# Output by halves of the tokens, the routed sum on TensorE, five scaled pairs and earlier taps in a Mamba and experts layer

**Profiler page.** The page is one execution under the profiler, slowest core; times in us unless marked ns, Lnnn a source line. Parts: engine busy times, 40 slices in busy tenths (PEclk is TensorE's granted clock), DMA queues, the critical chain, the costliest instruction groups (busy, mean ns, idle before and its releaser), DMA issues.

```text
span 68.0 us, 1396 instructions; the slowest of 8 cores (66.8 to 68.0 us)
## 1 busy us (share of the span) xinstructions
PE 62.2 (91%) x370; PEld 50.8 (75%) x370; DVE 46.9 (69%) x134; ACT 37.4 (55%) x78; POOL 29.5 (43%) x43
## 2 busy tenths in 40 slices
PE   2999999999999999999999999999999997999700
PEld 0337686888677767789856859999999996999600
DVE  0001059888137999899998846588799879987950
ACT  0521489573997796789962455963120499830000
POOL 3400000000075787004938999999960007792000
PEclk9999999999999999999999999999999999999999
DMA  0594389999999200000000000000000000000002
GB/s 0 85 262 121 84 175 247 299 314 293 309 331 352 96 5 0 0 0 0 0 0 0 5 0 0 0 10 0 0 0 5 0 0 0 10 0 0 14 5 82
DMA packets 1947, 5.28 MB, mean 78 GB/s; under 512 B 336, under 2 KB 1104, under 8 KB 1552
## 3 DMA queue, kind: packets, MB, share of 16 engines
q1 hardware_dynamic: 1504, 4.89, 24.5%
q10 hardware_dynamic: 432, 0.26, 1.4%
HBM read 5.02 MB, written 0.13 MB: 76 GB/s over the span
## 4 chain that ended last, share of the span: by engine, by line
PE 59%; DVE 15%; issue 13%; ACT 5%; POOL 3%; DVEq 1%; POOLq 0%; ACTq 0%
PE bank L342 59%; ACT weighed L783 2%; POOL weighed L934 2%; DVE out_sb L1297 2%; DVE pair L1255 2%; DVE work L1280 2%; ACT work L806 2%; POOL routed L936 1%; DVE seg L1005 1%; DVE so_far L1303 1%; DVE out_sb L1305 1%; DVE out_sb L1311 1%; ACT sq L789 1%; DVEq L1157 0%; DVE decayed L1015 0%
## 5 line engine op out<-in xcount | busy, mean ns | idle before, releaser
L342 PE MATMUL bank<-warm 128*128 128x512 bf16 x32 | 10.2, 457 | 1.3 <-DVE warm L1075 1.3
L342 PE MATMUL bank<-w_down,work 128*128 128x128 f32 x72 | 9.3, 276 | 0.0
L342 PEld LDWEIGHTS bank<-w_down,work 128*128 128x128 f32 x72 | 8.6, 192 | 0.0
L342 PEld LDWEIGHTS bank<-warm 128*128 128x128 bf16 x32 | 3.5, 115 | 5.7 <-issue 3.8
L806 ACT ACTIVATE work<-bank 128x512 f32<-128x512 f32 x9 | 5.5, 619 | 4.1 <-PE bank L342 4.0
L902 POOL TENSOR_SCALAR A_neg<-A_pos 128x32 f32<-128x32 f32 x1 | 0.3, 294 | 16.5 <-ACT A_pos L746 16.5
L783 ACT ACTIVATE weighed<-bank,combs 128x128 f32<-128x128 f32 x16 | 4.8, 430 | 4.0 <-DVE combs L1274 4.0
L934 POOL TENSOR_TENSOR weighed<-weighed 128x512 f32<-128x512 f32 x3 | 3.8, 1282 | 6.6 <-ACT weighed L783 6.6
L920 POOL TENSOR_TENSOR w_gate_lo<-w_gate,w_gate_hi 128x384 fp32r<-128x384 f32 x6 | 6.1, 1010 | 1.5 <-DVE t_one L1142 1.5
L920 POOL TENSOR_TENSOR w_up_lo<-w_up,w_up_hi 128x384 fp32r<-128x384 f32 x6 | 6.7, 1113 | 0.0
L1280 DVE TENSOR_TENSOR work<-work,bank 128x512 f32<-128x512 f32 x9 | 6.1, 682 | 0.8 <-ACT work L806 0.4
(11 more groups left out here) (203 smaller groups left out, 154.4 us busy)
## 6 DMA issues: line engine op xcount, KB each, us to landing
w_gate<-w_gate_in SPq DMA_DIRECT2D x1, 1152.0 KB, 8.9
w_up<-w_up_in SPq DMA_DIRECT2D x1, 1152.0 KB, 11.9
w_down<-w_down_in SPq DMA_DIRECT2D x1, 1152.0 KB, 14.7
lates<-lates_in SPq DMA_DIRECT2D x1, 272.0 KB, 4.8
setup<-setup_in SPq DMA_DIRECT2D x1, 263.0 KB, 4.2
w_mod<-w_mod_in SPq DMA_DIRECT2D x1, 256.0 KB, 4.1
projs<-projs_in SPq DMA_DIRECT2D x1, 144.0 KB, 2.2
x_sb<-x ACTq DMA_DIRECT2D x1, 128.0 KB, 3.8
```

What stands on the lines that cost most here:

```text
L342: return nc.tensor.matmul(out, lhsT, rhs, start=start, stop=stop)
```

**Starting point.**

| what | value |
|---|---|
| median of 3 runs | 69.77 us (69.61 to 69.79) |
| profiled execution | 69.67 us, span 68.0 us on its slowest core (66.8 to 68.0) |
| granted TensorE clock, all cores | 0.992 to 1.0 of full speed |
| busy | PE 91%, PEld 75%, DVE 69%, ACT 55%, POOL 43% |
| chain that ended last | PE 59%, DVE 15%, issue 13%, ACT 5%, POOL 3% |
| end | last add ends at 65.69 us, the store is issued at 65.76 us, and the span ends at 68.0 us |

**Computes.**

```python
sa, ca, ga, sb, cb, gb = modulation from silu(c) @ wmod       # ga, gb: size at least 0.25
h = layernorm(x) * (1 + ca) + sa
x = x + ga * mamba(h)            # in_proj, conv of 4 taps, silu, x_proj, dt, scan over 16 states, out_proj
h = layernorm(x) * (1 + cb) + sb
# experts: 16 routed ones of width 128, and a shared one of width 256
scores = sigmoid(h @ router_w.T) # 4 groups, the best 2 are kept; the best 4 experts in them
combine = chosen scores / their sum * 2.5
y = einsum(silu(h @ gate_w[e]) * (h @ up_w[e]), down_w[e])
routed = einsum('etd,te->td', y, combine)
shared = (silu(h @ sh_gate) * (h @ sh_up)) @ sh_down
out = x + gb * (routed + shared)
```

**Patch.**

- The taps' matmuls are issued ahead of the modulation's, and two warm-up matmuls ahead of the norm's sums are dropped. One of the five ahead of the first gates is dropped, and the row of gb is made before them.
- The product of pair 3 comes behind the route weights, and that of pair 5 ahead of check_decays.
- GpSimd scales the down weights of five pairs (4 to 8) by gb instead of three, and starts with it once the routing is done. It folds the sum of pairs 0 to 3 and scales it by gb_row.
- VectorE's two operations on the routed sum are gone; TensorE adds it to the shared part in PSUM by a matmul with the identity.
- The shared part, the last addition and the store are split by halves of the tokens, into two banks and two DMA queues (SyncE's and ScalarE's).

Hunks that only rename counts are left out.

```diff
@@ -57,10 +57,11 @@
 GB_BEHIND = 1
 
 DOWN_BEHIND = {3: (0,), 4: (1, 2), 5: (3,), 6: (4,), 7: (5,), 8: (6,)}
-LAST_STEPS = 2 * SUB * (PAIRS - 1 - WEIGHED) + 1
-PLAIN = 2
-
-FRONT_PE = ["xc_far", "xc_near", "var_far", "mod", "var_near", "taps", "pre_w", "in_far", "conv_far", "in_near", "gates",
+LAST_STEPS = 2 * SUB * (PAIRS - 1 - WEIGHED) + SUB
+DOWNS = PAIRS - 1 + SUB
+ROUTED_STEPS = WEIGHED + 1
+
+FRONT_PE = ["xc_far", "xc_near", "var_far", "taps", "mod", "var_near", "pre_w", "in_far", "conv_far", "in_near", "gates",
             "conv_near", "pre_far", "rows", "mods", "pre_near", "B_near", "C_and_CB", "S", "B_far", "res_w", "bound_u", "bound_state"]
 FRONT_ACT = ["c_exp", "sq_far", "sq_near", "lnv_far", "rstd_far", "lnv_near", "rstd_near", "w_pre", "abs_pre", "u1_far",
              "u0_far", "z", "u1_near", "u0_near", "A", "abs_far", "exp_far", "one_far", "mods", "ln_far", "abs_near", "exp_near",
@@ -227,7 +228,7 @@
         ps_xc2, ps_x2, ps_var2, ps_logits = (bank[k][:, 0:OWN] for k in (2, 7, 3, 4))
         ps_g, ps_u = [bank[0], bank[1]], [bank[k] for k in UP_BANK]
         ps_idle = bank[4]
-        ps_acc, ps_gb_row, ps_down = bank[4][:, 0:SUB * DM], bank[4][:, OWN:OWN + DM], [bank[k] for k in DOWN_BANK]
+        ps_acc, ps_gb_row, ps_down = [bank[4 + k][:, 0:DM] for k in range(SUB)], bank[4][:, OWN:OWN + DM], [bank[k] for k in DOWN_BANK]
         ps_check = bank[1]
 
         ps_rt = bank[5][:, 0:8 * SUB * EXPERTS].rearrange("p (k n) -> p k n", n=SUB * EXPERTS)
...
@@ -309,8 +310,8 @@
                     sp.dma_start(dst[:], sources[name]).then_inc(done, 16)
 
                 def store(t):
-                    sp.wait_ge(summed, (t + 1) * LAST_STEPS)
-                    sp.dma_start(out, out_sb[:]).then_inc(out_done, 16)
+                    sp.wait_ge(summed, (t + 1) * LAST_STEPS - 1)
+                    sp.dma_start(out[:, 0:1], out_sb[:, 0:1]).then_inc(out_done, 16)
 
                 def run(r):
                     start_run(sp, r)
...
@@ -413,18 +414,17 @@
                     mm(ps_xc[FAR][:, 0:OWN], center[:], x[:, COLS[FAR]]).then_inc(front_pe.step("xc_far"), 1)
                     pe.wait_ge(x_in[NEAR], 16)
                     mm(ps_xc[NEAR][:, 0:OWN], center[:], x[:, COLS[NEAR]]).then_inc(front_pe.step("xc_near"), 1)
-                    zeros(bank[6], 2)
                     act_wait("sq_far")
                     mm(ps_var[FAR][:, 0:OWN], ones[:], sq1[:, COLS[FAR]]).then_inc(front_pe.step("var_far"), 1)
+                    pe.wait_ge(w_setup, 16)
+                    for k in range(TAPS):
+                        last = mm(ps_taps[:, k * P:(k + 1) * P], conv_w[:, 1, k:k + 1].broadcast_to([P, P]), ident[:])
+                    last.then_inc(front_pe.step("taps"), 1)
                     pe.wait_ge(mod_in, 16)
                     dve_wait("c")
                     mod_vectors(ps_mod, w_mod01, 2).then_inc(front_pe.step("mod"), 1)
                     act_wait("sq_near")
                     mm(ps_var[NEAR][:, 0:OWN], ones[:], sq1[:, COLS[NEAR]]).then_inc(front_pe.step("var_near"), 1)
-                    pe.wait_ge(w_setup, 16)
-                    for k in range(TAPS):
-                        last = mm(ps_taps[:, k * P:(k + 1) * P], conv_w[:, 1, k:k + 1].broadcast_to([P, P]), ident[:])
-                    last.then_inc(front_pe.step("taps"), 1)
                     pe.wait_ge(w_front, 16)
                     for m in range(TILES):
                         last = mm(ps_wpre[:, m * DI:(m + 1) * DI], w_dt[:, m * P:(m + 1) * P], w_dtp[:])
@@ -543,8 +543,8 @@
                         pe.wait_ge(router, t * ROUTER_STEPS + ROUTER_READ)
                     if q >= DOWN:
                         pe.wait_ge(weighed_ready, t * WEIGHED + q - DOWN + 1)
-                    if t == 0 and q >= WEIGHED + PLAIN:
-                        pe.wait_ge(down_scaled, q - WEIGHED - PLAIN + 1)
+                    if t == 0 and q >= WEIGHED:
+                        pe.wait_ge(down_scaled, q - WEIGHED + 1)
                     for i in range(2):
                         for s in range(SUB):
                             last = mm(tokens_of(ps_down[q % DOWN], i * SUB + s), tokens_of(act_o[:, q], i * SUB + s), w_down[:, unit(q) + i])
@@ -553,17 +553,16 @@
                 def shared_down(t):
 
                     pe.wait_ge(mid_act.sem, mid_act.done("x2", t))
-                    pe.wait_ge(summed, t * LAST_STEPS + 2 * SUB)
-                    for s in range(SUB):
-                        mm(tokens_of(ps_acc, s), tokens_of(x2[:], s), ident[:], start=s == 0, stop=False)
                     pe.wait_ge(raw_ready, (t + 1) * PAIRS)
                     if t == 0:
-                        pe.wait_ge(down_scaled, PAIRS - WEIGHED - PLAIN)
-                    for i in range(2):
-                        for s in range(SUB):
-                            last = mm(tokens_of(ps_acc, s), tokens_of(act_o[:, PAIRS - 1], i * SUB + s), w_down[:, unit(PAIRS - 1) + i],
-                                      start=False, stop=i == 1 and s == SUB - 1)
-                    last.then_inc(down_ps, 1)
+                        pe.wait_ge(down_scaled, PAIRS - WEIGHED)
+                    for s in range(SUB):
+                        pe.wait_ge(summed, t * LAST_STEPS + 2 * SUB * (s + 1))
+                        mm(ps_acc[s], tokens_of(x2[:], s), ident[:], stop=False)
+                        for i in range(2):
+                            mm(ps_acc[s], tokens_of(act_o[:, PAIRS - 1], i * SUB + s), w_down[:, unit(PAIRS - 1) + i], start=False, stop=False)
+                        pe.wait_ge(routed_ready, (t + 1) * ROUTED_STEPS)
+                        mm(ps_acc[s], ident[:], tokens_of(routed[:], s), start=False).then_inc(down_ps, 1)
 
                 def tail(t):
                     residue = hz if t == 0 else yg
@@ -574,9 +573,9 @@
                         for m in range(TILES):
                             mm(ps_x2, w_res[:, m, 1], t_one[:, m], start=False, stop=False)
                     mm(ps_x2, w_res[:, 1, 1], residue[:, 1], start=False).then_inc(mid_pe.step("x2"), 1)
+                    mm(ps_gb_row, gb_bounded.broadcast_to([P, P]), ident[:])
                     if t == 0:
                         zeros(bank[0], WARM[4])
-                    mm(ps_gb_row, gb_bounded.broadcast_to([P, P]), ident[:])
                     pe.wait_ge(mid_act.sem, mid_act.done("h_hi", t))
                     first_gates(t)
                     pe.wait_ge(mid_act.sem, mid_act.done("h", t))
...
@@ -808,6 +807,8 @@
                             nc.scalar.copy(gb_row[:], ps_gb_row).then_inc(md.step("gb_row"), 1)
                         for weighed_pair in WEIGHED_BEHIND.get(q, ()):
                             weigh(t, weighed_pair)
+                    act.wait_ge(summed, (t + 1) * LAST_STEPS)
+                    act.dma_start(out[:, 1:2], out_sb[:, 1:2]).then_inc(out_done, 16)
 
                 def run(r):
                     def pe_wait(step):
@@ -921,19 +922,23 @@
 
                 def tail(t):
                     if t == 0:
+                        pool.wait_ge(mid_dve.sem, mid_dve.done("combine"))
                         pool.wait_ge(mid_act.sem, mid_act.done("gb_row"))
                         pool.wait_ge(w_big[2], 16)
-                        for q in range(WEIGHED + PLAIN, PAIRS):
+                        for q in range(WEIGHED, PAIRS):
                             units = slice(unit(q), unit(q) + 2)
                             G.tensor_mul(w_down[:, units], w_down[:, units], gb_row[:].unsqueeze(1).broadcast_to([P, 2, P])).then_inc(down_scaled, 1)
                     pool.wait_ge(weighed_ready, t * WEIGHED + 1)
                     for q in range(1, WEIGHED):
                         pool.wait_ge(weighed_ready, t * WEIGHED + q + 1)
                         if q >= 2:
-                            pool.wait_ge(routed_ready, t * WEIGHED + q - 1)
+                            pool.wait_ge(routed_ready, t * ROUTED_STEPS + q - 1)
                         G.tensor_add(weighed[:, 0], weighed[:, 0], weighed[:, q]).then_inc(routed_ready, 1)
-                    pool.wait_ge(routed_ready, t * WEIGHED + WEIGHED - 1)
-                    G.tensor_add(routed[:], weighed[:, 0, 0:SUB * DM], weighed[:, 0, SUB * DM:]).then_inc(routed_ready, 1)
+                    pool.wait_ge(routed_ready, t * ROUTED_STEPS + WEIGHED - 1)
+                    G.tensor_add(weighed[:, 1, 0:SUB * DM], weighed[:, 0, 0:SUB * DM], weighed[:, 0, SUB * DM:]).then_inc(routed_ready, 1)
+                    pool.wait_ge(routed_ready, t * ROUTED_STEPS + WEIGHED)
+                    G.tensor_mul(routed[:].rearrange("p (s d) -> p s d", d=DM), weighed[:, 1, 0:SUB * DM].rearrange("p (s d) -> p s d", d=DM),
+                                 gb_row[:].unsqueeze(1).broadcast_to([P, SUB, DM])).then_inc(routed_ready, 1)
 
                 def run(r):
                     if r == CHUNKS:
@@ -1281,34 +1286,25 @@
 
                 def weigh(t, q):
 
```

(41 more changed lines are left out.)

**Forecast.** The prediction took TensorE and the modulation to bound the start and VectorE to end the kernel. 1.3 us won less 0.45 us lost gave 0.85 us net: 68.9 us, 8 in 10 between 68.2 and 69.7 us.

**Effect.** Run time went up by 4.8%.

The kernel became slower. The executions that are compared took 72.86 and 73.21 us against 69.61 to 69.79 us before, a ratio of 1.0478 (95% interval 1.0427 to 1.0529). Two further executions of the changed kernel, 79.37 and 79.68 us, had two cores at a granted clock of 0.84 to 0.85 and are left out. The profiled execution took 72.86 us with a span of 71.3 us on its slowest core (70.7 to 71.3), against 69.67 us and 68.0 us.

A forecast was written before the change was run, and what follows sets the result against it.

The forecast's parts named there:

- the second store goes out as late as the only one did relative to the last add, so the split itself is worth little: End: splitting the store gains little; VectorE's half-sized last add was to end near 64.4 us, 1.3 us earlier.
- the five scalings on GpSimd fit between the route weights and the first use: Experts: GpSimd's five scalings of down weights fit in the time available; no loss was counted for them.
- way to the other side: GpSimd's longer chain or slowed VectorE operations delay the last matmuls by 1 us, giving 70.1 us; chance of slower 0.09.
- the pause of 0.50 us: Experts: TensorE's wait for pair 5's product, held behind VectorE's decay checks, goes because the product now comes first.
- the end of TensorE's last matmuls: End: TensorE's last matmuls, at 64.2 us before, should end near 64.0 us.
- 1.3 us: End: VectorE's half-sized last add ends near 64.4 us, 1.3 us earlier; the whole gain in the sum.
- VectorE's 1.12 us: End: two operations on the routed sum, 61.88 to 63.00 us, leave VectorE for about 0.5 us of matmuls and a GpSimd scaling.
- the modulation comes about 0.6 us later, 0.4 to 0.5 us lost: Start: tap matmuls (1.05 us) go first, dropped warm-ups return about 0.4 us; 0.4 to 0.5 us lost, nothing absorbing it.
- The 0.2 us for one warm-up matmul less: Experts: dropping one warm-up matmul ahead of the first gates was counted as 0.2 us.

**Why the forecast of 68.9 us was wrong.**

The forecast was 68.9 us, with 68.2 to 69.7 us as its range, and the kernel took 72.86 us and 73.21 us, against 69.7 us before. It had the cost of the start about right and missed in the middle and at the end.

**The main cause** has two parts. First, ScalarE, which was given half of the store, takes its branch to the end of the program only behind it: from the last addition to the end the changed kernel needs 4.10 us instead of 2.34 us (medians of eight cores), 1.76 us more, and 1.64 of them pass with the whole output in memory. With one store of both halves from SyncE (and the scalings moved, which act elsewhere) this stretch measured 2.48 us. Second, VectorE's decay checks, run beside GpSimd's scalings and additions, took 4.59 us instead of 1.64 us. With GpSimd's operations cut to one column they took 1.63 us and the last addition came 1.46 us earlier. From 69.7 us, these two make up 3.2 of the 3.3 us by which the time grew; the taps' order costs 0.4 us more, and the rest of the change gives 0.4 us back in the middle.

**The store.** The step "the second store goes out as late as the only one did relative to the last add, so the split itself is worth little" failed. The issue was indeed as prompt (67.24 us, 0.08 us after the addition). What was overlooked lies behind it. ScalarE must still take its branch to the end of the program, and its next instruction comes 2.86 us after the branch; before, this was over beside VectorE's last work (62.29 to 64.86 us), now it starts at 68.19 us, and SyncE waits 1.1 to 2.3 us for it with all data in memory. The Trainium skill's page "Runtime: NRT & Kernel Launch", section "Instruction fetch mechanics", says that a taken branch whose target lies outside the pages at hand waits for a DMA of the code; the trace agrees as far as it has the 2.86 us and 8 KB reads of the instruction queue at 68.72 and 69.23 us, behind the branch, that took 1.58 and 1.04 us, though it doesn't tie them to it.

The landing of the halves is not what held the changed kernel up: the output was in memory 2.11 us after the last addition, against 2.03 us before. But it stood in the way once ScalarE's branch was off the end. With that branch put ahead of ScalarE's store, the wait of the engines fell to 0.2 us, but the half took 2.7 us to land; with both halves from SyncE, the second took 3.0 us against 2.0 us of the single one. The stretch measured 3.37 and 3.54 us in these two kernels, 0.6 to 0.7 us less than in the changed one, and of that the times show 0.3 us at most (ratios of 1.0472 and 1.0438 against 1.0478, with intervals of about 0.005 and 0.011 to either side). The late halves go with reads of code. With both halves from SyncE, the last nine of 288 packets began only when an 8 KB read of code had ended (68.40 to 69.53 us), and on all eight cores the last packet began 0.18 to 0.33 us behind such a read. Where GpSimd's work was cut, no read of code ran while the packets did, on any core, and a half landed in 1.6 to 1.9 us. So the traces point at the branches of the other engines, whose code is read while the output is stored; no run moved them alone, and this part of the cause is argued, not shown.

**The checks.** The step "the five scalings on GpSimd fit between the route weights and the first use" looked at GpSimd's own time alone. They do fit: the first ended well ahead of TensorE's use of it. But they and the additions behind them ran beside VectorE's checks, each of which has its inputs in SBUF. A check that began well inside a GpSimd operation ended with that operation: one at 58.45 us, the first addition at 58.42 us; one at 59.86 us, the second addition at 59.84 us. An operation of 0.16 us cost 1.22 us so. Beside the scalings, a product with one input in PSUM stayed at 0.69 us and a reduction at 0.68 us. The Trainium skill's page "SBUF — State Buffer", section "Who interferes with whom", states that VectorE and GpSimd share a port pair as an exclusive lock, taken by operations with two inputs in SBUF and by some with one, but not by reductions; the trace agrees in each of these rows. The prediction named the slowed operations as its way to the other side, with 1 us and 70.1 us in all; the kind was right, and the size in the net effect on the last addition was 1.46 us.

The kernel before had the same wait in its routing, where it could be read ahead of the change. The router's comparison, with both inputs in SBUF, began beside the last of GpSimd's three scalings and took 1.23 us; in the changed kernel, whose scalings come later, it took 0.69 us. That is the gain of 0.56 us from the routing's start to combine (11.14 us to 10.58 us). The change moved the wait from one large operation to a chain of small ones.

**The order of the products.** The step "the pause of 0.50 us goes" was wrong in its sum, and with it the end of TensorE's last matmuls, which was to come 0.2 us earlier. The product of pair 3, put behind the route weights, now holds TensorE for 0.88 us at 54.20 us, and this pause stays (0.87 us) with GpSimd's work cut. There TensorE runs without a pause from then on and bounds the end: from its first gates to its last matmul it needs 24.14 us, against 23.48 us before. The stages from the start of the routing to the last addition add up to 22.89 us there (10.58 + 2.43 + 1.63 + 8.25) against 23.29 us before. So 0.40 us is what the rest of the change wins on this stretch, the shorter routing included; the prediction had 1.3 us for it, with VectorE's 1.12 us counted in full.

**The start.** The step "the modulation comes about 0.6 us later, 0.4 to 0.5 us lost" had the loss right. With the taps' matmuls put back behind the modulation the ratio fell from 1.0478 to 1.0418, 0.4 us, with an interval of about 0.005 to either side of each. Its working was off. From the end of the matmuls that centre the tokens to the modulation it takes 0.70 us before and 1.59 us in the changed kernel (medians of eight cores), so on most cores the modulation comes 0.9 us later than it would have for the same arrival of the tokens: of the taps' 1.05 us the two dropped warm-up matmuls gave back less than 0.2 us, not 0.4 us. What the time lost is less because it is set by the cores with the latest modulation, at 8.13 us before and at 8.65 us in the changed kernel. The 0.42 us between the two profiled cores is near the loss by luck, as the matmuls that centre the tokens ended 0.46 us earlier on the second. The 0.2 us for one warm-up matmul less was wrong: the gates wait for h_hi, which ends about 0.26 us ahead of them with four warm-up matmuls as with five.

**What to carry to other kernels.**

Before work moves to GpSimd, or stays there while VectorE's moves, lay the two timelines side by side: a chain of tiny VectorE operations with their inputs in SBUF can each wait for a whole GpSimd operation, so long GpSimd work belongs beside VectorE's PSUM products and reductions. A small operation is not safe for being small: 0.16 us became 1.22 us. An engine that is given the last store also brings along what its queue still has to do behind it; keep an engine with a branch still ahead of it off the end, and don't split a store of 128 KB that lands in 2.0 us without measuring the halves. Operations taken off the engine that ends last are worth only as much as the next engine leaves: 1.1 us were taken off VectorE here, and even with GpSimd's work cut the whole stretch was only 0.4 us shorter.

**What the runs showed that was not expected.**

- A taken branch of ScalarE's to the end of the program took 2.57 us (before), 2.86 us (changed) and 2.69 us (branch ahead of the store) until the next instruction, and 2.45 to 3.18 us over all cores and kernels; VectorE's took 0.6 us.
- A half of the output, 64 KB, took 1.6 to 3.4 us from issue to landing over all cores and kernels, the whole, 128 KB, 1.8 to 2.1 us before and up to 2.4 us with one store in the changed kernel.
- Between the routing and the last addition all eight cores keep time within a few hundredths of a microsecond, in one execution and from one kernel to the next (but for the checks, 0.34 us longer on one or two cores of four kernels, and for two cores at a clock of 0.97), so a change of one stage can be read from a single profile where the whole time scatters by 0.4 us.
